# Last layer of a four-layer gated cross-attention model: the router's work moved one tile closer to the attention, and the first scatters put ahead of the last two tiles' 1/std

**Profiler page.** The page is one execution under the profiler, slowest core; times in us unless marked ns, Lnnn a source line. Parts: engine busy times, 40 slices in busy tenths (PEclk is TensorE's granted clock), DMA queues, the critical chain, the costliest instruction groups (busy, mean ns, idle before and its releaser), DMA issues.

```text
span 878.8 us, 16240 instructions
## 1 busy us (share of the span) xinstructions
PE 725.5 (83%) x4940; PEld 600.7 (68%) x4941; DVE 527.5 (60%) x1505; ACT 451.3 (51%) x1444; POOL 426.6 (49%) x620
## 2 busy tenths in 40 slices
PE   5799998799974999998698988999896999609940
PEld 4478884599953888865688666777664777509940
DVE  4377664356546999964344576777543668754572
ACT  3466753133352666654244249999841777305520
POOL 1568773479866445516000624666523022375365
PEclk9699999999996999999799989999997999758985
DMA  9961107143251000013111131000150000025642
GB/s 284 274 193 49 50 25 245 50 133 120 88 129 48 1 1 1 1 50 95 43 54 45 46 85 47 1 1 2 48 159 0 1 2 1 7 75 171 168 131 72
DMA packets 91382, 65.85 MB, mean 75 GB/s; under 512 B 21156, under 2 KB 82246, under 8 KB 91318
## 3 DMA queue, kind: packets, MB, share of 16 engines
q1 hardware_dynamic: 81924, 45.31, 18.4%
q0 software_dynamic: 6992, 18.63, 6.4%
q10 hardware_dynamic: 2402, 1.12, 0.5%
HBM read 45.82 MB, written 16.68 MB: 71 GB/s over the span
## 4 chain that ended last, share of the span: by engine, by line
PE 25%; ACT 14%; issue 4%; DVE 4%; POOL 4%; DMA 1%; POOLq 0%; SPq 0%; DVEq 0%; ACTq 0%
PE psum L1151 7%; ACT probs L1296 6%; ACT region_c L1296 4%; PE psum L1161 3%; ACT probsT L1302 2%; PE psum L1082 2%; PE psum L1139 2%; POOL sorted_in L2427 2%; PE psum L1062 1%; PE psum L838 1%; PE psum L812 1%; PE psum L708 1%; POOL xn_all L2434 1%; PE psum L783 1%; PE psum L722 1%
## 5 line engine op out<-in xcount | busy, mean ns | idle before, releaser
L1302 ACT ACTIVATE probsT<-psum 128x640 f32<-128x640 f32 x112 | 84.2, 752 | 50.0 <-PE psum L812 49.7
L2127 DVE TENSOR_TENSOR hid<-hid,psum 96x128 f32<-96x128 f32 (+1 forms) x85 | 40.9, 504 | 85.8 <-ACT hid L1479 85.7
L2295 POOL TENSOR_SCALAR tile_var<-tile_mv 128x1 f32<-128x1 f32 x80 | 18.0, 225 | 145.5 <-DVE tile_mv L1560 145.1
L1151 PE MATMUL psum<-xnT,region_r 128*128 128x128 f32 (+1 forms) x644 | 84.0, 284 | 0.5 <-DVE region_r L2134 0.5
L1151 PEld LDWEIGHTS psum<-xnT,region_r 128*128 128x128 f32 (+1 forms) x644 | 78.0, 194 | 1.7 <-issue 0.7
L1479 ACT ACTIVATE hid<-psum 96x128 f32<-96x128 f32 (+1 forms) x85 | 35.8, 449 | 78.6 <-PE psum L1151 78.6
L1296 ACT ACTIVATE probs<-psum,row_max 128x77 f32<-128x77 f32 x256 | 70.9, 412 | 4.4 <-DVE row_max L1723 4.4
L2287 POOL DMA_INDIRECT xn_all<-sorted_out,pos x32 | 31.0, 970 | 77.3 <-DMA sorted_out<-y_out 68.1
L838 PE MATMUL psum<-region_a,probsT 128*128 128x72 f32 (+1 forms) x480 | 63.1, 279 | 1.6 <-DVE x L1564 1.5
L783 PE MATMUL psum<-keys,qT 128*128 128x308 f32 x192 | 61.9, 450 | 2.1 <-DVE qT L1765 0.9
L838 PEld LDWEIGHTS psum<-region_a,probsT 128*128 128x128 f32 x480 | 58.8, 194 | 2.5 <-DVE x L1564 2.5
(11 more groups left out here) (326 smaller groups left out, 2013.1 us busy)
## 6 DMA issues: line engine op xcount, KB each, us to landing
region_b<-in_L_ffn_up_weights POOLq DMA_DIRECT2D x9, 512.0 KB, 4.2
keys<-in_L_ffn_down_weights POOLq DMA_DIRECT2D x9, 512.0 KB, 4.1
region_a<-in_L_ffn_W SPq DMA_DIRECT2D x2, 2048.0 KB
sorted_in<-y_out SPq DMA_DIRECT2D x2, 2048.0 KB, 11.6
region_a<-sorted_in SPq DMA_DIRECT2D x16, 256.0 KB, 2.8
sorted_out<-region_a SPq DMA_DIRECT2D x16, 256.0 KB, 2.4
xin<-sorted_in SPq DMA_DIRECT2D x46, 64.0 KB, 1.8
sorted_out<-y_out SPq DMA_DIRECT2D x46, 64.0 KB, 1.5
```

The source lines that it names most:

```text
L1151: last = mm(bank(2 * w + k, (i * C + c) * P, (i * C + c + 1) * P, parts=cn), up_now[l][k][:, (2 * i + w) * F + c0:(2 * i + w) * F + c0 + c ...
L1302: last = run(probsT[k][:, :], psum[:, TRANSPOSED:TRANSPOSED + TW], ACT.Copy)
L2127: last = tt(hid[k][0:parts, a:b], hid[k][0:parts, a:b], bank(2 + k, a, b, parts=parts), ALU.mult)
```

**Starting point.**

| what | us |
| --- | --- |
| median of 3 runs (lowest, highest) | 879.47 (879.02, 882.7) |
| the profiled execution, its span | 880.65, 878.8 |
| TensorE busy | 725.5 (83% of the span) |
| VectorE busy | 527.5 (60%) |
| ScalarE busy | 451.3 (51%) |
| GpSimd busy | 426.6 (49%) |

**Task.**

```python
x = x + tanh(g_xattn[3]) * L3_xattn(layernorm(x), ctx)     # 8 heads
xf = layernorm(x)                                          # 2048 x 128
logits = xf @ router_w                                     # 2048 x 16
probs = softmax(logits);  w, idx = top_k(probs, 2)
# each expert takes its tokens in order, up to a capacity
hidden = silu(xe @ gate_w[e]) * (xe @ up_w[e]);  out = hidden @ down_w[e]
x = x + tanh(g_ffn[3]) * (sum over both choices of w * out)
```

**Change tried.** In the last layer ScalarE normalises tile t-3 instead of t-4, at the end of its round instead of ahead of the exponentials; TensorE transposes it one round later, behind the probabilities' transposes instead of ahead of them (four tiles behind instead of five). Logits, tops, counts and ranks of the first half come one round earlier on TensorE and VectorE, and bases and places earlier among the last updates of x; four tiles instead of five are left for the router's tail. On GpSimd the 1/std of tiles 14 and 15 moves out of the attention's loop: that of tile 14 comes behind the first two scatters, that of tile 15 behind three more.

```diff
--- before.py
+++ after.py
@@ -348,7 +348,7 @@
         xnT_of = {0: region_c[:, 2880:2880 + TILES * P], 1: region_a[:, 3328:3328 + TILES * P],
                   2: region_a[:, 4096:4096 + TILES * P], 3: region_c[:, 0:TILES * P]}
         xn_of = {l: xn_all[:, :] for l in range(3)} | {3: keys[:, 2464:2464 + TILES * D]}
-        LAG = {0: 4, 1: 4, 3: 5}
+        LAG = {0: 4, 1: 4, 3: 4}
         hidT_of = {0: keys[:, 0:4096], 1: keys[:, 0:4096], 2: region_c[:, 0:4096]}
         up_now = {l: [(region_r if l < 3 else region_a[:, 7168:9216])[:, k * 1024:(k + 1) * 1024] for k in range(2)] for l in (0, 1, 3)}
         wide = [region_a[:, 4096 + k * 512:4096 + (k + 1) * 512] for k in range(6)]
@@ -804,12 +804,17 @@
                     pe.wait_ge(s[ready], z[ready] + u + 1)
                     if not very_first:
                         pe.wait_ge(s["probsT_sbuf"], z["probsT_sbuf"] + u)
-                    if l in STREAMED and h == 0 and t >= LAG[l]:
-                        u2 = t - LAG[l]
+                    streamed = l in STREAMED and h == 0 and t >= LAG[l]
+
+                    def second_norm(u2):
                         pe.wait_ge(s["xn2_ready"], z["xn2_ready"] + u2 + 1)
-                        tr(psum[:, TRANSPOSED + TW:TRANSPOSED + TW + P], xn_of[l][:, u2 * D:(u2 + 1) * D], ident[:, :])
+                        return tr(psum[:, TRANSPOSED + TW:TRANSPOSED + TW + P], xn_of[l][:, u2 * D:(u2 + 1) * D], ident[:, :])
+                    if streamed and l < 3:
+                        second_norm(t - LAG[l])
                     for i, c in enumerate(CHUNKS):
                         last = tr(psum[:, TRANSPOSED + i * P:TRANSPOSED + (i + 1) * P], P_SLOTS[l][k][:, c:c + P], ident[:, :])
+                    if streamed and l == 3:
+                        last = second_norm(t - LAG[l])
                     last.then_inc(s["probsT_psum"], 1)
 
                 def attend(t, h, k, first_tile):
@@ -849,13 +854,13 @@
                     o = bank(OUT, 384, 384 + D) if l == 3 else bank(MIX, 0, D)
                     if l == 3:
                         pe.wait_ge(s["out_scaled"], z["out_scaled"] + (t + 2 if exists(t + 1, TILES) else t + 1))
-                        if 3 <= t < TILES - 2:
-                            if t == 3:
+                        if 2 <= t < TILES - 2:
+                            if t == 2:
                                 pe.wait_ge(s["router_in"], ROUTER_IN[3])
                             pe.wait_ge(s["probsT_sbuf"], z["probsT_sbuf"] + t + 3)
-                            mm(bank(OUT, 136, 152), xnT_of[3][:, (t - 3) * P:(t - 2) * P], router_w[:, :], start=True, stop=True)
-                        if t in (TILES - 4, TILES - 3):
-                            ranks(0, t - (TILES - 4))
+                            mm(bank(OUT, 136, 152), xnT_of[3][:, (t - 2) * P:(t - 1) * P], router_w[:, :], start=True, stop=True)
+                        if t in (TILES - 5, TILES - 4):
+                            ranks(0, t - (TILES - 5))
                     mm(o, outT[:, :], wo[:, :], start=True, stop=True).then_inc(s["proj_psum"], 1)
 
                 def new_x_read(t):
@@ -1028,8 +1033,8 @@
 
                 pe.wait_ge(s["probs_ready"], z["probs_ready"])
                 pe.wait_ge(s["probsT_sbuf"], z["probsT_sbuf"])
-                for a, b in ((TILES - 5, TILES - 2), (TILES - 2, TILES)):
-                    done = a > TILES - 5
+                for a, b in ((TILES - 4, TILES - 2), (TILES - 2, TILES)):
+                    done = a > TILES - 4
                     pe.wait_ge(s["xn2_ready"], z["xn2_ready"] - TILES + b)
                     if done:
                         pe.wait_ge(s["rT_sbuf"], z["rT_sbuf"] + 1)
@@ -1038,7 +1043,7 @@
                     last.then_inc(s["rT_psum"], 1)
                     pe.wait_ge(s["rT_sbuf"], z["rT_sbuf"] + done + 1)
                     for t in range(a, b):
-                        i = t - (TILES - 5)
+                        i = t - (TILES - 4)
                         last = mm(bank(0, 16 * i, 16 * (i + 1)), xnT_of[3][:, t * P:(t + 1) * P], router_w[:, :], start=True, stop=True)
                 last.then_inc(s["logits_psum"], 1)
                 for c in range(2):
@@ -1336,14 +1341,14 @@
                         t = 2 * i + k
                         if l == 3:
                             probs_copy(t, 0, k)
-                            if exists(t - 4, TILES):
-                                second_norm(l, t - 4, z)
                             if exists(t + 1, TILES):
                                 exps(t + 1, 0, 1 - k)
                             if exists(t - 2, TILES):
                                 out_copy(t - 2)
                             if exists(t + 3, TILES):
                                 normalised(t + 3, 1 - k)
+                            if exists(t - 3, TILES):
+                                second_norm(l, t - 3, z)
                         elif l == 0:
                             probs_copy(t, 0, 0)
                             if exists(t - 3, TILES):
@@ -1383,8 +1388,6 @@
                 if l == 3:
                     out_copy(TILES - 2)
                 if l in STREAMED:
-                    if l == 3:
-                        second_norm(l, TILES - 4, z)
                     second_norm(l, TILES - 3, z)
                     if l < 2:
                         second_norm(l, TILES - 2, z)
@@ -1784,10 +1787,10 @@
                     y = bank(OUT, 384, 384 + D) if l == 3 else bank(OUT if l == 2 else MIX, 0, D)
                     if l == 0:
                         dve.wait_ge(s["x_biased"], z["x_biased"] + t + 1)
-                    if l == 3 and 3 <= t < TILES - 2:
-                        copy(r["logit"][:, (t - 3) * 16:(t - 2) * 16], bank(OUT, 136, 152))
-                    if l == 3 and t in (TILES - 4, TILES - 3):
-                        choice_ranks(0, t - (TILES - 4))
+                    if l == 3 and 2 <= t < TILES - 2:
+                        copy(r["logit"][:, (t - 2) * 16:(t - 1) * 16], bank(OUT, 136, 152))
+                    if l == 3 and t in (TILES - 5, TILES - 4):
+                        choice_ranks(0, t - (TILES - 5))
                     update_x(t, k, y, l, z)
 
                 def second_norm(t):
@@ -1824,15 +1827,18 @@
                                 scale_out(t - 1, 1 - k)
                             if exists(t + 3, TILES):
                                 normalised(t + 3, 1 - k, False)
-                            if t in (TILES - 7, TILES - 6):
-                                choice_tops(0, t - (TILES - 7), 0, HALF // 2)
+                            if t in (TILES - 8, TILES - 7):
+                                choice_tops(0, t - (TILES - 8), 0, HALF // 2)
+                            if t == TILES - 4:
+                                choice_tops(0, 0, HALF // 2, HALF)
                             if t == TILES - 3:
-                                choice_tops(0, 0, HALF // 2, HALF)
-                            if t == TILES - 2:
                                 choice_counts(0, 0)
                                 choice_tops(0, 1, HALF // 2, HALF)
+                            if t == TILES - 2:
+                                choice_counts(0, 1)
                             if t == TILES - 1:
-                                choice_counts(0, 1)
+                                choice_local(0)
+                                choice_bases(0)
                         elif l == 0:
                             if exists(t - 2, TILES):
                                 new_x(t - 2, k)
@@ -1868,30 +1874,28 @@
                     body(i)
                 if l == 3:
                     new_x(TILES - 3, 1)
-                    choice_local(0)
+                    choice_places(0, 0)
                 elif l != 2:
                     new_x(TILES - 2, 0)
                 if l == 2:
                     second_norm(TILES - 3)
                 scale_out(TILES - 1, 1)
                 if l == 3:
-                    choice_bases(0)
                     new_x(TILES - 2, 0)
-                    choice_places(0, 0)
                 new_x(TILES - 1, 1)
+                if l == 3:
+                    choice_places(0, 1)
+                    choice_experts(0)
                 if l == 2:
                     second_norm(TILES - 2)
                     second_norm(TILES - 1)
-                if l == 3:
-                    choice_places(0, 1)
-                    choice_experts(0)
 
             def router_phase(l, z):
                 if l == 2:
                     return
 
                 dve.wait_ge(s["logits_psum"], z["logits_psum"] + 1)
-                link(copy(r["logit"][:, (TILES - 5) * 16:TILES * 16], bank(0, 0, 5 * 16)))
+                link(copy(r["logit"][:, (TILES - 4) * 16:TILES * 16], bank(0, 0, 4 * 16)))
                 for c in range(2):
                     choice_tops(1, c, 0, HALF)
                     choice_counts(1, c)
@@ -2348,7 +2352,7 @@
                     def body(i):
```

(6 more changed lines are left out.)

**After the run.** Run time stayed within half a per cent, down by 0.48%.

The kernel after takes 874.57 us (median of 6 runs, 872.82 to 878.42) against 879.13 us of before (6 runs beside it, 877.71 to 882.7): ratio 0.9952, 95% interval 0.9931 to 0.9973. Taken once more later it was 873.24 us against 878.67 us, ratio 0.9939 (0.9917 to 0.9961). The profiled execution after is 876.76 us with a span of 874.9 us; busy times are those of before (TensorE 725.6 us, VectorE 527.2 us, ScalarE 451.8 us, GpSimd 426.8 us).

The account below looks back on a forecast made before the run. It took ScalarE's row in the attention's steady rounds, then GpSimd's scatter stream, as the bounds. The sum was 879.5 - 3.4 - 1.9 = 874.2 us; it predicted 874.4, range 872.0 to 877.0.

Parts of the forecast that it names:

- 3.4 us for the scatters: GpSimd's scatter stream behind the last attention: first scatter 6.5 us earlier, less 2 x 1.5 for both 1/std; net about 3.4.
- more than 0.5%: Whole kernel: faster by over 0.5%, chance 0.62; within 0.5% had 0.32, slower 0.06.
- the scatters' earlier start: GpSimd behind the attention: places follow x of tile 13, so the first scatter could start near 758.7, 6.5 us earlier.
- What the two 1/std give back: GpSimd's scatter stream: the two 1/std, now inside it, take back 2 x 1.5 us of the earlier start.
- The row taken for the sixteenth scatter: GpSimd's stream before: the sixteenth scatter was read as starting at 783.15, 18.0 us after the first at 765.19.
- the attention's term: Last layer's attention: six light rounds at 0.45 us less 1.0 us for rounds 12 and 13, leaving about 1.9 us.
- The term of the light rounds: Attention's steady rounds from tile 4 on: normalisation moves into ScalarE's idle time, at best about 0.45 us in each of six.
- The loaded rounds: Attention rounds carrying the router's tops and counts on VectorE: no gain, and about 0.5 us lost in each of 12 and 13.
- The later second half: Second half's logits come some 2.8 us later relative to the attention's end; several us of slack should absorb it.
- A slower time: VectorE stretches four rounds by 1 us, later tile 15 delays experts' numbers past the landing: 884 us; slower had chance 0.06.

**Why the prediction was right.**

The change was forecast to take 5.1 us off, to 874.4 us; 874.57 us was measured, 4.6 us off by the medians, with an interval of 2.4 to 6.1 us from the ratio. The direction and the main mechanism held. The two terms of the sum, 3.4 us for the scatters and 1.9 us for a shorter attention, were not the right size: the trace shows 3.9 and 0.6. That 874.4 and 874.57 lie so close is luck, since these errors partly cancel and the times of before spread over 5 us (877.71 to 882.7). Whether the change gives more than 0.5%, as was held most likely, isn't settled: the two ratios are 0.9952 and 0.9939, and both intervals contain 0.995.

- **The main cause is the scatters' earlier start.** The first of the 16 indirect DMAs on which the experts wait (GpSimd's scatters of the first half's rows) starts 7.05 us earlier, counted from the attention's first product with the values as all counted times here (68.34 against 75.39 us), the sixteenth 4.48 us earlier, TensorE's first expert work 4.37 us earlier. Before, the places were ready at 72.8 us, but the last 1/std, ahead in GpSimd's queue, held the first scatter to 75.39; after, the places are ready at 67.5 and the 1/std of the last two tiles no longer stands ahead. Of the 7.05 us, 0.57 come from a shorter attention. The rest, 6.48, had been forecast as 6.5 from where the places would fall.
- **What the two 1/std give back** was forecast as 3.0 us. The 1/std of tiles 14 and 15, before ahead of all scatters, now stand between them; from the first to the sixteenth it is 21.79 us instead of 19.22, so they cost 2.57. Net of it the scatters gave 3.9 us, not 3.4. The row taken for the sixteenth scatter was the fifteenth; the difference of two streams of equal length did not feel it.
- **It takes both parts.** With the 1/std of the last two tiles put back ahead of the scatters, and all else as changed, the kernel took 877.03 us (ratio to before 0.9968 to 1.0001) and the sixteenth scatter came 2.08 us later. With the 1/std moved alone in the old kernel it took 881.54 us against 879.09, and the sixteenth came 0.59 us later than before: the places were then what the first scatter waited for. With the choices of the first half put back into their old rounds it took 877.51 us (0.9976 to 1.0015), and GpSimd idled 5.65 us ahead of the first scatter until the places were ready. One engine's queue waits for whatever is last in front of it; taking one of two waits away uncovers the other. In the kernel after the two end together, the places at 758.91 and the 1/std of tile 13 at 758.96 us. The Trainium skill, PSUM — Partial Sum Buffer, section Engine vs sequencer instructions, states that the queues of ScalarE, VectorE and GpSimd are strictly first in, first out. The trace agrees: with the 1/std in front, scatters whose places were ready at counted 67.5 us started at 72.99.
- **The step that failed is the attention's term.** Six light rounds, in which VectorE carries no choices, were to give 0.45 us each, and two rounds loaded with choices to cost 0.5 us each. That was put down as 1.9 us, though it makes 1.7; 874.4 is what the sum gives with 1.7. The attention ended 0.57 us earlier. The rounds in us, each from TensorE's products with the values of one tile to those of the next:

| round from tile | 4 | 5 | 6 | 7 | 8 | 9 | 10 | 11 | 12 | 13 | 14 |
| --- | --- | --- | --- | --- | --- | --- | --- | --- | --- | --- | --- |
| before | 4.79 | 4.67 | 4.68 | 4.67 | 4.73 | 4.98 | 4.32 | 4.67 | 4.47 | 4.93 | 4.10 |
| after | 4.30 | 4.30 | 4.29 | 4.72 | 4.99 | 4.14 | 4.30 | 4.72 | 5.59 | 4.09 | 4.58 |

The term of the light rounds was mis-sized: from tile 4 to tile 12 the kernel gains 1.75 us and not 2.7. Light rounds do shorten, those from tiles 4 to 6 by 0.37 to 0.49 us. But the tops (VectorE's picking of the experts), which it had in rounds 8, 9, 12 and 13, are now in rounds 7, 8, 11 and 12, and rounds with tops don't shorten: 4.72, 4.99, 4.72 and 5.59 us, where they took 4.73, 4.98, 4.47 and 4.93. TensorE waits at their end for VectorE's update of x (0.26, 0.69, 0.27 and 1.70 us). So two light rounds, 7 and 11, became loaded ones. The loaded rounds from tile 12 on cost 0.76 us, near the forecast 1.0. And one cost had no term: the products of tile 4 start 0.42 us later than before, as the router's tile enters the rounds one tile earlier. The heaviest round of the kernel after, on VectorE and TensorE (timeline, [idle before]):

```profile
744.81 0.22 DVE L1958 CAST r_bf<-region_r 128x128 bf16<-128x128 f32 x1
...
745.27 0.24 DVE L1945 SCALAR_TENSOR_TENSOR region_r<-region_r 128x64 f32<-128x64 f32 x1
...
746.57 0.27 DVE L1950 TENSOR_TENSOR region_r<-region_r,rm_m 128x64 f32<-128x64 f32 x1
...
746.88 0.80 DVE L1726 TENSOR_REDUCE row_max<-psum 128x8 f32<-128x616 f32 x1
...
747.67 0.28 DVE L1965 TENSOR_TENSOR region_r<-psum,region_r 128x128 f32<-128x128 f32 x1
...
748.07 0.35 DVE L1567 SCALAR_TENSOR_TENSOR x<-psum,tanh_g,x 128x128 f32<-128x128 f32 x1
...
748.48 1.43 PE L843 MATMUL psum<-region_a,probsT 128*128 128x136 f32 x10 [1.70 <-DVE x L1567]
```

VectorE goes from the counts (744.81) through the tops (745.27 to 746.84), the row maxima and the ranks to the update of x at 748.07 with hardly a gap, and TensorE waits 1.70 us for that update. This round takes 5.59 us against 4.47 before. With the choices in their old rounds the attention was 1.6 us further ahead at the products of tile 13.
- **Nor is a shorter attention what pays.** With ScalarE's and TensorE's new orders alone in the old kernel, the light rounds shortened to 4.30 us and the attention ended 0.67 us earlier, more than in the kernel after; the sixteenth scatter, behind both 1/std as before, came 0.41 us earlier, and the time was 878.00 us against 878.67, no difference that can be measured. ScalarE's order without TensorE's made rounds of 4.87 us: the normalisation left ScalarE's row, but TensorE waited for it ahead of the probabilities.
- **The later second half cost nothing,** as forecast. Tile 15's normalisation comes behind five scatters, and the last logits reach VectorE 14.2 us after the last round's product with the values instead of 11.4, the forecast 2.8 later. The copies of the first experts' weights still end at 786.66 us, 2.8 us ahead of the first product that needs them (789.48); before it was 9.3 us (782.95 to 792.25). A slower time was held possible above all if the experts' numbers came after the landing of the rows, and this slack was left.
- **Left open.** From the experts' first transposes to the first gather the traces show 35.51 and 35.62 us after and 36.66 before. The forecast had no such term. The stretch follows the time at which TensorE's full clock comes back, 5.4 and 5.7 us behind the first transposes in the two traces after and 7.9 before. In the five variants the stretch is 35.16 to 36.53 us without following how long TensorE had idled, so the 1.1 us can't be credited to the change, nor is it shown to be chance.

**What to carry to other kernels.**

An in-order queue in front of a long series is worth a look at every wait that stands ahead of the first item: move what the series does not need behind its first items, but only as far as the next input of the series is early too, for otherwise the same work is merely inserted into the critical series. When work is moved into an engine's idle time, follow its result as well: the consumer's place in its own queue has to move with it. And count the load of each round by engine before work is moved a round earlier; a mean of the idle time hides the rounds that are full.

**What the runs showed of the hardware.**

TensorE's granted clock went to its lower level (0.50, 1.2 GHz) at different rounds. Counted from the attention's first product with the values, it fell at 66.6 us in the kernels before and after, at the products of the last tile. In the two variants that had short rounds and the choices in their old place (the kernel after with the choices put back, and the kernel before with ScalarE's and TensorE's new orders) it fell at 60.1 and 59.7 us, at the products of tile 14. The ten products then took 2.63 us instead of 1.43, and that round 5.72 us instead of 4.10 of the kernel before. Ahead of these products TensorE had waited 1.06 and 1.05 us for VectorE. Such a wait alone does not do it: with ScalarE's new order alone in the old kernel TensorE waited 1.05 us at the same tile, and the clock fell at 66.6. Each variant was profiled once, and the first of the two in one of its two longest executions of ten, so how regular the early fall is isn't shown.

The way back differs as well. Windows of the kernel before, then of the kernel after (length; busy us of TensorE, its weight loads, VectorE, ScalarE, GpSimd; granted clock; DMA share; GB/s):

```profile
795.00:797.00 2.00, 2.00 (x12) 2.00 (x11) 0.46 (x1) 0.83 (x2) 1.45 (x2) 0.50 0.12 47
797.00:799.00 2.00, 2.00 (x18) 2.00 (x18) 1.38 (x5) 0.45 (x2) 1.64 (x2) 0.91 0.61 184
```

```profile
791.00:793.00 2.00, 2.00 (x15) 2.00 (x15) 0.00 (x0) 0.88 (x2) 1.39 (x3) 0.71 0.61 188
793.00:795.00 2.00, 2.00 (x21) 2.00 (x19) 1.49 (x5) 0.86 (x3) 1.70 (x2) 1.00 0.33 108
```

From the experts' first transposes (789.51 and 786.74 us) to the full clock it took about 7.9 us before and 5.4 us after (0.91 over 2 us is 0.36 us at the lower level of 0.50, 0.71 is 1.16 us). The same worked out for all eight traces from windows of 0.5 us, beside the time from those transposes to the first gather, all in us:

| kernel | TensorE's idle before them | to the full clock | to the first gather |
| --- | --- | --- | --- |
| before, ScalarE's order alone | 16.43 | 5.1 | 35.16 |
| after | 9.56 | 5.4 | 35.51 |
| after, again | 9.56 | 5.7 | 35.62 |
| after, choices put back | 9.72 | 7.0 | 36.02 |
| after, 1/std put back | 16.23 | 7.1 | 36.22 |
| before, 1/std alone | 9.83 | 7.3 | 36.50 |
| before, both orders | 16.48 | 7.9 | 36.53 |
| before | 16.14 | 7.9 | 36.66 |

The later the full clock, the longer the stretch, by 1.5 us from the first row to the last, a third of what the change is worth; the idle ahead of it has no such order.

In the series of scatters an indirect DMA occupies GpSimd for 0.96 us, and they start 1.26 us apart. In the kernel after the sixteenth's row ends at 782.49 us, and the load that waits for its data is issued at 783.83. The Trainium skill, Perfetto Trace Analysis, section DMA Instruction — SWDGE (GPSIMD), states that the profiled end of such an instruction is the end of writing its descriptors and not that of the data's movement; the trace agrees with 1.3 us between the row's end and that load.
